# A two-layer graph-attention kernel: another form of the ELU, and another order of work around the turn of a joint

### Which function is being tuned?

```python
# x: 16 batches of 512 nodes x 256 features; adj: 16 x 512 x 512
def attention_1(adj, h, W1, a_src, a_dst, b1):      # 4 heads of 128
    xl = (h @ W1).reshape(B, N, H, F)
    e = leaky_relu(asrc[:, :, None, :] + adst[:, None, :, :], 0.2)
    attn = softmax(where(mask[..., None], e, -1e9), axis=1)
    return einsum('bsdh,bshf->bdhf', attn, xl).reshape(B, N, H * F) + b1
...
h = maximum(layernorm(x), 0);  x = x + attention_0(h, adj, W_proj, ...)   # stage "a": 8 heads of 32
h = maximum(layernorm(x), 0)
h = elu(attention_1(adj, h, W1, ..., b1))                                 # stage "b"
x = x + attention_2(adj, h, W2, ..., b2)                                  # stage "c": 1 head of 256
```

### What does the change do?

ELU becomes max(x, min(exp(x), 1) - 1), with x read from PSUM by VectorE in place of a ScalarE copy, and one of two buffers EL by turns. VectorE does three passes for every head, GpSimd one subtraction for every head. The ELU of head h-1 stands ahead of outputs1(h) on VectorE. On TensorE transpose_y(3) moves ahead of sums0(5), the four project2 come together ahead of sums0(7), and spread_a(1) comes ahead of project1(2). On VectorE the second scaled_values0 moves behind h_low, and low_part moves ahead of bounds("b").

```diff
-        EX = y_store[:, NB * F1:NB * F1 + N]
-        RL = y_store[:, NB * F1 + N:NB * F1 + 2 * N]
+        EL = [y_store[:, NB * F1 + q * N:NB * F1 + (q + 1) * N] for q in range(2)]
...
-            def elu(n, h):
-
-                pool.wait_ge(s_ex.sem, s_ex.after(n, h + 1))
-                pool.tensor_tensor(EX, EX, one[:].to_broadcast([P, N]), ALU.subtract).then_inc(s_em.sem, 1)
-                pool.wait_ge(s_em.sem, s_em.after(n, 3 * h + 1))
-                pool.tensor_tensor(GT[0][:, h, :], EX, RL, ALU.add).then_inc(s_em.sem, 1)
-                pool.wait_ge(s_em.sem, s_em.after(n, 3 * h + 2))
-                pool.tensor_tensor(EX, EX, GT[0][:, h, :].bitcast(F32), ALU.subtract).then_inc(s_em.sem, 1)
-                pool.wait_ge(s_em.sem, s_em.after(n, 3 * h + 3))
-                pool.tensor_tensor(GT[1][:, h, :], EX, RL, ALU.add).then_inc(s_gt.sem, 1)
+            def elu_low(n, h):
+
+                pool.wait_ge(b_m.free.sem, b_m.free.after(n, 3 + h))
+                pool.tensor_tensor(GT[1][:, h, :], EL[h % 2], GT[0][:, h, :].bitcast(F32), ALU.subtract).then_inc(s_gt.sem, 1)
...
                 for h in range(H1):
-                    if Bt and h == 1:
-                        elu(nb, 0)
                     if A:
                         combine(na, h + 1)
+                    if Bt and h >= 1:
+                        elu_low(nb, h - 1)
                 if A:
                     x1(na, pa, 0)
                     combine(na, 5)
+                if Bt:
+                    elu_low(nb, 3)
+                if A:
                     combine(na, 6)
                     combine(na, 7)
                     x1(na, pa, 1)
...
-            def elu_parts(n, h):
+            def elu_exp(n, h):
                 act.wait_ge(b_m.full.sem, b_m.full.after(n, 3 + h))
-                if started(n, h):
-                    act.wait_ge(s_gt.sem, s_gt.after(n, h))
-                act.activation(RL, b_m.t[:], ACT.Relu, bias=b1c[:, h:h + 1])
-                act.activation(EX, b_m.t[:], ACT.Relu, bias=b1n[:, h:h + 1], scale=-1.0).then_inc(b_m.free.sem, 1)
-                act.wait_ge(b_m.free.sem, b_m.free.after(n, 3 + h))
-                act.activation(EX, EX, ACT.Exp, scale=-1.0).then_inc(s_ex.sem, 1)
+                if started(n) or h >= 2:
+                    act.wait_ge(s_gt.sem, s_gt.after(n, h - 1))
+                act.activation(EL[h % 2], b_m.t[:], ACT.Exp, bias=b1c[:, h:h + 1]).then_inc(s_ex.sem, 1)
...
             def elu(n, h):
 
+                e = EL[h % 2]
                 dve.wait_ge(s_ex.sem, s_ex.after(n, h + 1))
-                dve.scalar_tensor_tensor(GT[0][:, h, :], EX, -1.0, RL, ALU.add, ALU.add).then_inc(s_el.sem, 1)
-                dve.wait_ge(s_el.sem, s_el.after(n, 2 * h - 1))
-                dve.scalar_tensor_tensor(EX, EX, -1.0, GT[0][:, h, :].bitcast(F32), ALU.add,
-                                         ALU.subtract).then_inc(s_el.sem, 1)
-                dve.wait_ge(s_el.sem, s_el.after(n, 2 * h))
-                dve.tensor_tensor(GT[1][:, h, :], EX, RL, ALU.add).then_inc(s_gt.sem, 1)
+                dve.tensor_scalar(e, e, 1.0, -1.0, ALU.min, ALU.add).then_inc(s_neg.sem, 1)
+                dve.wait_ge(s_neg.sem, s_neg.after(n, h + 1))
+                dve.scalar_tensor_tensor(GT[0][:, h, :], b_m.t[:], b1c[:, h:h + 1], e, ALU.add, ALU.max)
+                dve.scalar_tensor_tensor(e, b_m.t[:], b1c[:, h:h + 1], e, ALU.add, ALU.max).then_inc(b_m.free.sem, 1)
...
                     if Bt:
                         if h + 1 < H1:
                             weights_b(nb, pb, h + 1)
+                        if h >= 1:
+                            elu(nb, h - 1)
                         outputs1(nb, h)
-                        if h >= 2:
-                            elu(nb, h - 1)
...
                     final(nb, (1,))
                 if NX:
                     values0(nx, 1)
-                    scaled_values0(nx, 1)
                 if Bt:
                     final(nb, (2,))
                 if A:
                     h_low(na, 0, b_o[0])
                     h_low(na, 1, b_o[1])
                 if NX:
+                    scaled_values0(nx, 1)
                     rest(nx)
+                    low_part(nx)
                 if A:
                     bounds("b", na, b_m, 1)
-                if NX:
-                    low_part(nx)
                 if Bt:
                     final(nb, (3,))
...
                     all_lows(na, (3,))
+                    spread_a(na, 1)
                 if Bt:
                     project1(nb, 2)
                     project1(nb, 3)
                 if A:
-                    spread_a(na, 1)
...
                     if Bt:
                         sums1(nb, pb, h)
+                    if NX and h == H1 - 1:
+                        transpose_h("a", nx, 0, a_m, 0)
+                    if Bt and h == H1 - 1:
+                        transpose_y(nb, h)
                     if A:
                         sums0(na, h + 2)
-                if NX:
-                    transpose_h("a", nx, 0, a_m, 0)
-                if Bt:
-                    transpose_y(nb, H1 - 1)
                 if A:
                     spread_a(na, 7)
                 if NX:
@@ -1184,15 +1171,13 @@
                     pe.wait_ge(s_gt.sem, s_gt.after(nb, H1))
                     if not started(nb):
                         pe.wait_ge(split_w["c"].sem, split_w["c"].after(0, 4))
-                    project2(nb, 0)
-                    project2(nb, 1)
+                    for b in range(NB):
+                        project2(nb, b)
+                if NX:
+                    transpose_scalars("a", nx, a_m, 3, a_m, 3)
                 if A:
                     sums0(na, 7)
-                if Bt:
-                    project2(nb, 2)
-                    project2(nb, 3)
-                if NX:
-                    transpose_scalars("a", nx, a_m, 3, a_m, 3)
+                if NX:
                     project0(nx, 0)
                 if Bt:
```

More of the change, by code:

```diff
@@ L126, in gnn_kernel @@
         one = sb("one", [P, 1])
-        b1n = sb("b1n", [P, H1])
         power = sb("power", [P, NB])
@@ L198, in gnn_kernel @@
         s_hth = signal("ht_high_b", KB)
-        s_el = signal("elu_steps_dve", 2 * (H1 - 1))
+        s_neg = signal("elu_negative", H1)
         cst = signal("cst")
@@ L243, in gnn_kernel @@
         s_ex = signal("exp_done", H1)
-        s_em = signal("elu_steps_pool", 3)
         s_gt = signal("gt_done", H1)
@@ L514, in joint @@
                         act.wait_ge(wb_in.sem, wb_in.after(0, 16 * 8))
-                        act.wait_ge(cst_b.sem, 2)
                     row_exps("b", nb, b_m, 2)
@@ L528, in joint @@
                     if Bt and h >= 1:
-                        elu_parts(nb, h - 1)
+                        elu_exp(nb, h - 1)
                     if A:
@@ L537, in joint @@
                 if Bt:
-                    elu_parts(nb, 3)
+                    elu_exp(nb, 3)
                 if NX:
@@ L588, in fold @@
                     dve.wait_ge(wb_in.sem, wb_in.after(0, 16 * 8))
-                    dve.tensor_scalar(b1n[:], b1c[:], -1.0, None, ALU.mult).then_inc(cst_b.sem, 1)
                 dve.tensor_tensor(pr, w, att.unsqueeze(1).to_broadcast([P, nk, nh, c]), ALU.mult).then_inc(setup.sem, 1)
```

### Where does the old version spend its time?

The page is one execution under the profiler, slowest core; times in us unless marked ns, Lnnn a source line. Parts: engine busy times, 40 slices in busy tenths (PEclk is TensorE's granted clock), DMA queues, the critical chain, the costliest instruction groups (busy, mean ns, idle before and its releaser), DMA issues.

```text
span 1332.7 us, 30744 instructions
## 1 busy us (share of the span) xinstructions
PE 1155.7 (87%) x12272; PEld 994.3 (75%) x12464; DVE 1004.5 (75%) x2298; ACT 750.8 (56%) x1410; POOL 527.7 (40%) x607
## 2 busy tenths in 40 slices
PE   4759989898998989899898989989898998989785
PEld 2548868787886878778687877868787786878665
DVE  4487788788778878877887787788788778877572
ACT  3635747475574746557574655747475574746321
POOL 2343435253443525434352534435253443524220
PEclk9879999999999999999999999999999999999897
DMA  5000100100100010011001011000101110000000
GB/s 169 18 32 17 33 17 18 48 18 33 33 33 17 17 48 18 32 33 33 17 18 48 18 32 33 33 17 18 48 18 33 33 33 17 2 17 2 1 17 16
DMA packets 27964, 38.01 MB, mean 29 GB/s; under 512 B 1456, under 2 KB 18992, under 8 KB 27824
## 3 DMA queue, kind: packets, MB, share of 16 engines
q1 hardware_dynamic: 27824, 36.05, 8.3%
HBM read 27.66 MB, written 8.39 MB: 27 GB/s over the span
## 4 chain that ended last, share of the span: by engine, by line
PE 39%; DVE 33%; ACT 13%; POOL 8%; issue 6%; DMA 0%; DVEq 0%; ACTq 0%; POOLq 0%
PE b_banks L1103 9%; DVE weights L768 6%; ACT SIGN L473 6%; PE a_o L1087 6%; PE a_o L1073 4%; DVE v_store L701 4%; PE b_banks L977 3%; PE a_o L996 3%; PE b_banks L978 3%; PE b_banks L979 3%; DVE GT_high L717 3%; ACT y_store L493 2%; ACT y_store L494 2%; PE b_banks L969 2%; DVE y_store L719 2%
## 5 line engine op out<-in xcount | busy, mean ns | idle before, releaser
L473 ACT ACTIVATE SIGN<-a_g,NEGR 128x512 int8<-128x512 f32 x512 | 309.4, 692 | 55.6 <-PE a_g L1048 55.4
L1103 PEld LDWEIGHTS b_banks<-V,weights 128*128 128x128 f32 x2048 | 244.0, 195 | 4.9 <-issue 1.2
L1103 PE MATMUL b_banks<-V,weights 128*128 128x129 f32 x2048 | 243.3, 278 | 0.8 <-DVE V L739 0.8
L1087 PE MATMUL a_o<-v_store,HIGH 128*128 128x66 bf16 x2048 | 214.7, 197 | 27.3 <-DVE HIGH L751 27.3
L1087 PE MATMUL a_o<-rest_store,HIGH 128*128 128x66 bf16 x2048 | 214.4, 197 | 0.0
L1087 PE MATMUL a_o<-LOW,HIGH 128*128 128x66 bf16 x2048 | 214.1, 196 | 0.0
L1087 PEld LDWEIGHTS a_o<-LOW,HIGH 128*128 128x128 fp8e4 x2048 | 197.2, 99 | 0.0
L1087 PEld LDWEIGHTS a_o<-rest_store,HIGH 128*128 128x128 fp8e4 x2048 | 196.8, 99 | 0.0
L1087 PEld LDWEIGHTS a_o<-v_store,HIGH 128*128 128x128 fp8e4 x2048 | 195.9, 99 | 0.0
L768 DVE SCALAR_TENSOR_TENSOR weights<-b_banks,SC_b,MASK 128x512 f32<-128x512 f32 x256 | 174.1, 741 | 12.0 <-PE b_banks L1048 11.9
L751 DVE TENSOR_TENSOR HIGH<-SIGN,MASKT 128x512 int32<-128x512 int32 x128 | 112.6, 879 | 72.9 <-ACT SIGN L473 72.6
(11 more groups left out here) (170 smaller groups left out, 2582.8 us busy)
## 6 DMA issues: line engine op xcount, KB each, us to landing
ADJ<-in_adj_dram SPq DMA_DIRECT2D x16, 1024.0 KB, 5.4
X<-in_x_dram SPq DMA_DIRECT2D x16, 512.0 KB, 3.9
out_dram<-OUT SPq DMA_DIRECT2D x16, 512.0 KB, 3.0
V<-in_L_gnn_W_dram SPq DMA_DIRECT2D x2, 512.0 KB, 8.2
WP<-in_L_gnn_W_proj_dram SPq DMA_DIRECT2D x1, 256.0 KB
weights<-in_L_gnn_W_att_dram SPq DMA_DIRECT2D x1, 256.0 KB
weights<-in_L_gnn_att_dst_dram SPq DMA_DIRECT2D x1, 256.0 KB, 8.8
weights<-in_L_gnn_att_src_dram SPq DMA_DIRECT2D x1, 256.0 KB, 8.8
```

The lines of the kernel that those rows point to most:

```text
L473: ins = act.activation(SIGN[h % 2][:, b, :], a_g.t[:], ACT.Sign, bias=NEGR[:, b, h:h + 1])
L1087: ins = pe.matmul(bk.t[:, at:at + 2 * C0], HIGH[h % 2][:, j, b * P:(b + 1) * P].bitcast(F8), PARTS[k][:, j, h], start=(j == 0 and k == 0), ...
L1103: ins = pe.matmul(bk.t[:, at:at + F1 + 1], W[(p + h) % 2][:, j, b * P:(b + 1) * P], V1[:, j, h, :], start=(j == 0), stop=(j == NB - 1))
```

### How long did it take before?

| | before |
|---|---|
| time, median of 3 runs | 1332.41 us (1331.73 to 1333.07) |
| the profiled execution's own time | 1334.48 us, span 1332.7 us |
| TensorE matmul busy | 1155.7 us, 87% |
| VectorE busy | 1004.5 us, 75% |
| ScalarE busy | 750.8 us, 56% |
| GpSimd busy | 527.7 us, 40% |
| mean granted TensorE clock | 0.962 of full speed |
| chain that ended last | TensorE 39%, VectorE 33%, ScalarE 13%, GpSimd 8%, issue 6% |

### What was expected?

TensorE bounds the head loop, the last outputs and the work they release the turn, VectorE's list the joint's end. 0.7 - 0.5 + 1.9, about 2.1 to 2.5 us over some 15 joints, gives 1297 us (1274 to 1322, 8 in 10).

### Faster or slower?

The edit saved 3.0% of the run time.

| | before | after |
|---|---|---|
| time, median | 1332.07 us (4 runs) | 1291.53 us (4 runs, 1290.96 to 1293.98) |
| profiled execution, span | 1332.7 us | 1289.8 us |
| TensorE matmul busy | 1155.7 us | 1137.5 us |
| VectorE busy | 1004.5 us | 982.2 us |
| ScalarE busy | 750.8 us | 674.8 us |

The ratio is 0.9703 (95% interval 0.9683 to 0.9724): the changed kernel is 3.0% faster, 40.5 us. The experiments further down have their own runs of the kernel before beside them, and their ratios are against those: 1334.3 us for the first four, 1334.1 us for the two with added matmuls. One of the thirteen executions beside the first four took 2243 us and is left out of the ratios.

A forecast was written before the change was run, and what follows sets the result against it.

The forecast's parts named there:

- the turn: From the last outputs to project2: the chain falls from 7.4 to some 5.6 us, saving 1.5 to 1.8 us.
- the joint's end: Second scaled_values0 leaves the chain ahead of h_low and runs short; next joint's scores start about 1.7 us earlier; 1.9 us counted.
- The outputs of stage "a" behind sums0(7): Behind the turn: sums0(7) now comes last, so the outputs behind it delay stage "c" weights; about 0.9 us lost.
- The head loop: VectorE takes about 3.5 us more before the last outputs, against about 3.8 us idle; 0.5 us of loss allowed.

The follow-up runs named there:

- the first four: Against the kernel before: VectorE's joint's-end order alone 1304.88 us, GpSimd's passes later 1296.75; against the changed kernel: that order undone 1336.49, GpSimd's subtraction ahead of combine(5) 1293.14 us.

### Why was the prediction right, and where its terms were off?

The prediction was 1297 us, in a range of 1274 to 1322; 1291.5 us was measured. The direction and the largest term were right, two terms were off, and the clock was missing. That the number came so near is partly luck: in a full joint at full clock the gain was 2.28 us where the sum had 2.1, because the turn was counted about 1.0 us too high, the loss behind it 0.7 us too high and the joint's end 0.6 us too low. The upper end of the forecast's 2.1 to 2.5 us does not follow from its own terms, which reach 2.3.

**The main cause.** Most of the gain is VectorE's order at the end of a joint. With that order alone the kernel took 1304.9 us; with everything but that order it took 1336.5 us, against 1334.3 us for the kernel before beside them. VectorE's scaling of the second half of the values had taken 2.42 us because GpSimd's pass over the first half ran beside it; put behind h_low (the split of the activations) it takes 0.76 us, and TensorE's scores of the next joint start 1.99 us earlier. When only GpSimd's two passes were made to start later, VectorE's order as before, the scaling fell to 0.78 us, the joint at full clock from 76.50 to 74.84 us, and the kernel took 1296.8 us. The Trainium skill, page "SBUF — State Buffer", section "Who interferes with whom", says that a VectorE instruction with two SBUF inputs contends with a GpSimd instruction that reads SBUF, and that the one that comes second blocks. By that rule the scaling ends about its own 0.78 us behind GpSimd's pass, and the trace agrees: it ended 0.63 us behind. When the order of the two engines was turned round it was GpSimd's pass that grew, from 1.95 to 2.85 us.

**The joint's end, forecast 1.9 us a joint.** It gave 2.46 us at full clock (1.99 to the scores, 0.47 from there to ScalarE's first SIGN), of which 0.10 us was lost again ahead of sums1. The mechanism was right and the term a little small: TensorE had waited 0.62 us for low_part before all_lows, the first sums of stage "a" that read it, and that wait went too.

**The turn, forecast a saving of 1.5 to 1.8 us.** It gave 0.62, from 8.23 to 7.61 us. This step failed. It summed the activation's own chain, from the last outputs to project2, to 5.6 us and took that for the turn. The chain itself was not the error: where nothing stood in its way it was done 4.8 us behind the outputs. Two other lists are longer. GpSimd's subtraction stood behind combine(5), which waits for the sums of a head of stage "a", sums0(5); with it put first the turn fell to 7.06 us. And at 7.06 us TensorE is busy 6.54: transposes, sums0(5), sums0(6) and the scores of batch nx stand ahead of project2 in its list and cannot be shortened by a faster activation. In the one joint without a batch nx the turn of that kernel took 5.73 us.

**The outputs of stage "a" behind sums0(7), forecast a loss of 0.9 us.** It was 0.22 us (11.36 to 11.58). TensorE is busy through the whole of this stretch in both kernels, and in the changed kernel the chain of waits runs through TensorE's matmuls to the weights of stage "c", not through those outputs.

**The head loop, forecast a loss of 0.5 us.** It was 0.48 (22.20 to 22.68). VectorE's busy time there rose from 18.41 to 20.37 us. In the chain of the changed kernel a wait of 0.56 us stands before the transposes of head 2. VectorE's timeline shows the outputs they wait for starting 0.4 us after the sums had ended, without a gap behind the activation of the head before. So the three terms of the activation and of TensorE's order, -0.62, +0.48 and +0.22, leave 0.08 us of loss, where 0.2 us of gain was forecast.

**What was missing: the clock.** The two profiled executions differ by 42.9 us. 2.28 us of shorter path in 13 full joints is 30 us of it, the one joint without a batch nx gives 5 us, and what lies outside these joints 2 us; the remaining 6 us is fewer stretches at half clock. TensorE's clock fell from 2.4 to 1.2 GHz nine times between 205 and 1190 us in the kernel before, six times in the changed one, each time in the stretch where TensorE waits for the signs and the weights of stage "a": ahead of one of these falls in the kernel before it had been busy 2.33 of 4.00 us. VectorE's order at the joint's end alone shows the cost: equal at full clock to the whole change, 74.17 against 74.22 us a joint, that kernel was 13 us slower, and its full joints lost 1.7 us each to the clock, those of the whole change 0.8. With idle gaps of that stretch filled by matmuls in both kernels, the difference was gone, 1287.7 and 1286.0 us. The Trainium skill, page "TensorE: Matmul & The Clock Gate", section "What's actually happening", says that the clock follows how busy TensorE has been of late; the filled kernels agree with that. The whole change thus owes about 6 us of its gain, 0.49 us in each of 13 full joints, to a clock that nothing in it was aimed at. Why the changed kernel's clock falls less often than that of the kernel with the joint's end alone is open. The same idle stretch stands in every joint and brings the clock down only in some: in every second one in the changed kernel, and in one of 13 where only GpSimd's passes were later, with the same gaps as before. No run varied the joint's length alone.

### What carries over to other kernels?

Before shortening an engine's work on the critical path, see what the neighbour engine does at the same moment: a VectorE pass that takes three times its usual time beside GpSimd is mended by moving either of the two. One constant in a wait took 37.5 us off this kernel, about 22 us of it by the shorter joint and most of the rest by the clock. When a chain of dependent steps gets shorter, list what each engine must do in program order before the end of it; the longest of those lists, not the chain, is the new length. And compare kernels by a period at full clock as well as by their time, since here some 12 us of difference came from the clock between two kernels whose full joints have the same path.

### What did the runs show of the hardware?

In the kernel before, seven of the nine falls of TensorE's clock came behind gaps of which none was longer than 1 us, such as 0.98 and 0.85 us with TensorE busy 2.33 of 4.00 us. The changed kernel, with one gap of 2.1 to 2.3 us at that place, had fewer falls, six against nine. Ten short matmuls a joint, whose results nobody uses, took the kernel with only the joint's end reordered from 1304.9 to 1287.7 us, and its falls from eight to two. And the executions of that unfilled kernel spread from 1298.5 to 1307.8 us, more than those of the changed kernel (1291.0 to 1294.0).
